# Interleaving neighbouring stages at their borders, and another set-up, in a linear-attention, windowed-attention and feed-forward kernel

**Trace summary.** How to read it: one execution, slowest core, us unless ns; L and a number is a source line. 1 busy time by engine, 2 the same in 40 slices (tenths; PEclk the granted TensorE clock), 3 DMA queues, 4 the chain that set the end, 5 groups by cost and what they waited for, 6 DMA issues and landing times. The chain is left out here.

```text
span 1805.4 us, 54585 instructions
## 1 busy us (share of the span) xinstructions
PE 1683.2 (93%) x18244; PEld 1157.7 (64%) x18372; DVE 1446.0 (80%) x3283; ACT 1298.3 (72%) x3588; POOL 1036.9 (57%) x1015
## 2 busy tenths in 40 slices
PE   4999999958999999999979997999999999996997
PEld 2666666635777777777755664677777777764654
DVE  1777777768899999999957775899999999984997
ACT  3888888837988989898962223888989898983221
POOL 0333333327777777777743323777777777772564
PEclk9999999979999999999998998999999999998999
DMA  4111111121111111111113321111111111112343
GB/s 109 51 47 46 49 53 47 41 56 31 42 36 41 44 41 35 43 42 43 34 42 87 95 76 36 34 45 41 35 43 42 43 33 44 41 39 65 107 125 86
DMA packets 209335, 94.05 MB, mean 52 GB/s; under 512 B 90818, under 2 KB 200300, under 8 KB 209260
## 3 DMA queue, kind: packets, MB, share of 16 engines
q1 hardware_dynamic: 209260, 93.09, 19.7%
HBM read 51.03 MB, written 25.23 MB: 42 GB/s over the span
## 5 line engine op out<-in xcount | busy, mean ns | idle before, releaser
L821 ACT ACTIVATE pr<-banks,nb,rr 128x128 f32<-128x128 f32 x1024 | 455.8, 465 | 4.8 <-DVE nb L890 4.8
L726 POOL TENSOR_TENSOR rr<-ss,half_neg 128x16 f32<-128x16 f32 x128 | 374.3, 2924 | 19.0 <-POOL ss L723 17.0
L743 POOL TENSOR_TENSOR pr<-pr,rl 128x512 f32<-128x512 f32 x256 | 266.1, 1040 | 101.3 <-DVE rl L852 101.3
L860 DVE TENSOR_REDUCE ss<-sq 128x16 f32<-128x1024 f32 x128 | 156.1, 1220 | 76.6 <-ACT sq L770 63.8
L821 ACT ACTIVATION_READ_ACCUMULATOR pr<-banks,nb,rr 128x1 f32 x1024 | 217.4, 212 | 0.0
L1190 ACT ACTIVATE f_g<-banks,b_s 128x512 f32<-128x512 f32 (+1 forms) x96 | 65.8, 686 | 199.8 <-PE banks L1274 190.6
L868 DVE TENSOR_REDUCE mx<-banks 128x8 f32<-128x1024 f32 x128 | 156.0, 1218 | 8.2 <-PE banks L992 7.4
L370 POOL TENSOR_SCALAR a_ve<-a_mv 128x2 f32<-128x2 f32 x96 | 21.1, 220 | 232.0 <-DVE a_mv L381 228.9
L949 PE MATMUL banks<-ident,pr 128*128 128x128 f32 x1024 | 140.8, 280 | 5.9 <-POOL pr L743 5.9
L734 POOL TENSOR_TENSOR krot<-ka,rr 128x512 f32<-128x512 f32 x128 | 133.4, 1043 | 22.4 <-POOL rr L726 11.7
L812 ACT COPY pT<-banks 128x512 f32<-128x512 f32 x128 | 75.0, 586 | 96.1 <-PE banks L949 96.1
(11 more groups left out here) (124 smaller groups left out, 4250.5 us busy)
## 6 DMA issues: line engine op xcount, KB each, us to landing
ve<-vt SPq DMA_DIRECT2D x128, 128.0 KB, 2.2
hs<-y_d SPq DMA_DIRECT2D x128, 64.0 KB, 1.9
yt<-y_d SPq DMA_DIRECT2D x64, 128.0 KB, 2.1
y_d<-yn SPq DMA_DIRECT2D x64, 128.0 KB, 2.0
f_h<-y_d SPq DMA_DIRECT2D x128, 64.0 KB, 2.0
f_y<-y_d SPq DMA_DIRECT2D x64, 128.0 KB, 2.2
xa<-in_L_attn_x SPq DMA_DIRECT2D x32, 128.0 KB, 2.1
xr<-in_L_attn_x SPq DMA_DIRECT2D x32, 128.0 KB, 2.3
```

The lines of the kernel that those rows point to most:

```text
L726: nc.gpsimd.tensor_tensor(rr[:, r, :], ss[:, r, :], half_neg[:], ALU.pow).then_inc(T["rr"], 1)
L743: nc.gpsimd.tensor_tensor(pr[:, e], pr[:, e], rl[:, e].unsqueeze(2).broadcast_to([P, UH, P]), ALU.mult).then_inc(T[("ne", "no")[e]], 1)
L821: a = nc.scalar.activation(pr[:, e, j, :], bank[e][:, j * P:(j + 1) * P], ACT.Exp, bias=nb[:, X.t, UH * e + j:UH * e + j + 1], scale=rr[:, ...
L860: nc.vector.tensor_reduce(ss[:, 2 * X.p + X.t, :], sq[:].rearrange("p (h d) -> p h d", d=DH), AX.X, ALU.add).then_inc(T["ss"], 1)
```

**Starting point.**

| what | value |
|---|---|
| median of 3 runs | 1808.47 us (1808.35 to 1809.93) |
| the profiled execution | 1807.17 us, span 1805.4 us |
| mean granted TensorE clock | 0.979 |
| TensorE (PE) busy | 1683.2 us, 93% |
| VectorE (DVE) busy | 1446.0 us, 80% |
| ScalarE (ACT) busy | 1298.3 us, 72% |
| GpSimd (POOL) busy | 1036.9 us, 57% |

**Task.**

```python
def attn(x):                     # 16 heads of 8, 64 random features
    q, k, v = split_heads(x @ w_qkv.T)
    fm = lambda t: exp(t @ rf.T / sqrt(64) - norm(t))
    q, k = fm(q), fm(k)
    o = (q @ (k.T @ v)) / (q @ sum(k) + 1e-6)
    return merge_heads(o) @ w_out.T + b_out

def ffn(x):                      # 2 layers, 8 heads of 64, window 64
    for l in range(2):
        h = shift_token(x)
        q, k, v = split_heads(h @ wqkv[l])
        q, k = rotary_xpos(l2norm(q) * q_scale[l], l2norm(k) * k_scale[l])
        x = x + merge_heads(local_attention(q, k, v)) @ wo[l]
        h = layernorm(shift_token(x)) * ln_g[l] + ln_b[l]
        a, g = split(h @ w1[l] + b1[l])
        x = x + (a * gelu(g)) @ w2[l] + b2[l]
    return x

x = x + layernorm(attn(layernorm(x)))
return x + layernorm(ffn(layernorm(x)))
```

**Modification.** The common wait (phase_end) is gone. Each engine's program now holds blocks of both stages around a border: the last steps of the first stage (B+1 and B+2) stand before the first slots of the window stage, the last feed-forward step M before slot 1 of the next layer, and the first feed-forward steps (-3 to -1) among the last four window slots. Loads wait for the store of the batches that they read; two early projections of a window stage use other PSUM banks, and some waits on banks are added. In the set-up, the random features come in one load, are repeated, turned on TensorE and multiplied by a mask, in place of sixteen transposing loads; the first two x loads go ahead. The late loads come in steps 0 to 4 and their tables are made in step B-3.

```diff
 def setup_sync(sp):
-    sp.wait_ge(set_id, 1)
-    for g in range(4):
-        for h in range(4):
-            r = 32 * g + h * DIM_A
...
-                load(sp, rfb[r:r + DIM_A, h * FEAT:(h + 1) * FEAT], rf.rearrange("f d -> d f"))
+    for b in range(2):
+        sp.dma_start(xa[:, b], x[b:b + 1].rearrange("b (t p) d -> p (b t) d", p=P)).then_inc(A[f"x_in{b}"], 16)
+    load(sp, rf_raw[:, :], rf)
...
+    sp.wait_ge(set_id, 1)
 def setup_vector(dve):
...
-    nc.vector.tensor_scalar(rfa[:], rfb[:], FEAT ** -0.5, None, ALU.mult)
+    nc.vector.tensor_copy(rf_rep[:], rf_raw[:].unsqueeze(1).broadcast_to([FEAT, P // DIM_A, DIM_A])
+                          ).then_inc(set_rf, 1)
...
+    dve.wait_ge(set_ps, 5)
+    nc.vector.tensor_tensor(rfa[:].rearrange("p (h f) -> p h f", f=FEAT),
+                            bank[4][:, 0:FEAT].unsqueeze(1).broadcast_to([P, 4, FEAT]),
+                            hones[:, P:P + 4].unsqueeze(2).broadcast_to([P, 4, FEAT]), ALU.mult
+                            ).then_inc(set_done, 1)
 def setup_tensor(pe):
...
+    pe.wait_ge(set_rf, 1)
+    nc.tensor.transpose(bank[4][:, 0:FEAT], rf_rep[:].rearrange("f r d -> f (r d)"), ident[0:FEAT, 0:FEAT]
+                        ).then_inc(set_ps, 1)
 def steps(eng, step, between=None):
-    parts = {0: 0, 1: 1, 2: 2, B - 1: 3, B: 4}
...
-    for i in range(B - 3, B + 3):
+    for i in range(B - 3, B + 1):
         one(i)
 def t_sync(sp, l, i, p):
+    def stored(b):
+        if l == 0:
+            sp.wait_ge(A[f"out{b % 2}"], 32 * half_count(b))
+        else:
+            m = b // 2
+            sp.wait_ge(G[f"out{m % 2}"], 32 * (M // 2) * (l - 1) + 32 * half_count(m))
     def load_h(b, q):
+        if isinstance(b, int) and b < 2:
+            stored(b)
...
+def at(X, k):
+    return isinstance(X.x, int) and X.x == 2 * B * X.l + k
 def q_bank(X):
-    return bank[6 + X.t]
+    return bank[0] if at(X, 1) else bank[6 + X.t]
 def k_bank(X):
-    return bank[7 - X.t]
+    return bank[4] if at(X, 0) else bank[7 - X.t]
...
+def t_slots(eng, slot, ahead, behind):
+    for k in range(8):
+        ahead(k)
+        slot(k // 2, k // 2 % 2, k % 2)
     with eng.Fori(4, B - 2, 2) as i:
+        for k in range(4):
+            slot(i + k // 2, k // 2, k % 2)
+    for k in range(2 * B - 4, 2 * B + 4):
+        slot(k // 2, k // 2 % 2, k % 2)
+        behind(k - 2 * B)
...
+def f_step(parts, i, odd):
+    for f, d in parts:
+        k = i + d
+        if not (isinstance(k, int) and not 0 <= k < M):
+            f(k, odd=odd ^ (d % 2 == 1))
...
-def phase(eng, k):
-    eng.wait_ge(phase_end, k)
+def seam(eng, l, a_end, f_end):
+    def ahead(k):
+        if l == 0:
+            a_end(k)
+        elif k == 1:
+            f_end(l - 1)
+    return ahead
 @block.sync
...
+    def behind(l):
+        def one(k):
+            if k == -2:
+                for p in range(2):
+                    sp.wait_ge(T[f"out{p}"], 16 * (B // 2 * l + 4))
+                f_step(parts(l), -3, True)
+                f_step(parts(l), -2, False)
+            if k == 0:
+                f_step(parts(l), -1, True)
+        return one
...
 @block.vector
...
+    def a_end(k):
+        if k < 3:
+            a_dve(dve, B + 1, A1, odd=True, part=k)
+        if k == 3:
+            a_dve(dve, B + 2, A2, odd=False)
+    def f_end(l):
+        f_step(parts(l), M, False)
+    def behind(l):
+        def one(k):
+            if k in (1, 2):
+                f_step(parts(l), k - 3, k == 2)
+        return one
+    steps(dve, lambda *a, **k: a_dve(dve, *a, **k), lambda i: i == B - 3 and setup_late(dve))
 @block.tensor
...
-        phase(pe, 2 * l + 1)
-        t_steps(pe, halves(pe, l, t_pe))
-        phase(pe, 2 * l + 2)
+    def a_end(k):
+        if k == 1:
+            a_pe(pe, B + 1, A1, odd=True)
+    def behind(l):
+        def one(k):
+            if k == 2:
+                f_step(parts(l), -1, True)
+        return one
+        t_slots(pe, slot(l), seam(pe, l, a_end, f_end), behind(l))
+        f_steps(pe, parts(l))
+    f_end(L - 1)
```

More of the change, by code:

```diff
@@ L74, in norm_rows @@
             ones[32 * g + h * DIM_A:32 * g + (h + 1) * DIM_A, row] = 1.0
-    return neg, ones
+    own = np.zeros((P, 4), np.float32)
+    for p in range(P):
+        own[p, p // DIM_A % 4] = FEAT ** -0.5
+    return neg, np.concatenate([ones, own], 1)
 def build(nc, x, w_qkv, w_out, b_out, rf, wqkv, q_scale, k_scale, wo, ln_g, ln_b, w1, b1, w2, b2, out,
@@ L115, in build @@
         rfa = sb("rfa", [P, 4 * FEAT])
-        rfb = sb("rfb", [P, 4 * FEAT])
+        rf_raw = sb("rf_raw", [FEAT, DIM_A])
+        rf_rep = sb("rf_rep", [FEAT, P // DIM_A, DIM_A])
         rfn = sb("rfn", [P, 4 * FEAT])
-        hones = sb("hones", [P, P])
+        hones = sb("hones", [P, P + 4])
         wq_raw = sb("wq_raw", [P, 4, P])
@@ L142, in build @@
         set_ps = sem("set_ps")
+        set_rf = sem("set_rf")
         set_done = sem("set_done")
@@ L160, in setup_sync @@
         def setup_sync(sp):
-            sp.wait_ge(set_id, 1)
-            for g in range(4):
-                for h in range(4):
-                    r = 32 * g + h * DIM_A
-                    with nc.allow_non_contiguous_dma(reason="a 64x8 matrix, once"):
-                        load(sp, rfb[r:r + DIM_A, h * FEAT:(h + 1) * FEAT], rf.rearrange("f d -> d f"))
+            for b in range(2):
+                sp.dma_start(xa[:, b], x[b:b + 1].rearrange("b (t p) d -> p (b t) d", p=P)).then_inc(A[f"x_in{b}"], 16)
+            load(sp, rf_raw[:, :], rf)
             load(sp, wq_raw[:, 0:3, :], w_qkv.rearrange("(c p) i -> p c i", p=P))
             load(sp, wq_raw[:, 3, :], w_out)
+            load(sp, hones[:, :], ones_c.ap() if hasattr(ones_c, "ap") else ones_c)
             load(sp, rfn[:, :], neg_c.ap() if hasattr(neg_c, "ap") else neg_c)
-            load(sp, hones[:, :], ones_c.ap() if hasattr(ones_c, "ap") else ones_c)
             load(sp, bout[:, :], b_out.rearrange("(a d) -> a d", a=1).broadcast_to([P, D]))
+            sp.wait_ge(set_id, 1)
         def late_loads(sp, part):
+            if not 0 <= part <= 2 * L:
+                return
             if part == 0:
@@ L211, in setup_vector @@
         def setup_vector(dve):
-            nc.vector.memset(zrow[:], 0.0)
-            nc.vector.memset(rfb[:], 0.0).then_inc(set_id, 1)
+            nc.vector.memset(zrow[:], 0.0).then_inc(set_id, 1)
             nc.vector.memset(kvb[:], 0.0).then_inc(set_done, 1)
@@ L223, in setup_vector @@
                 nc.vector.tensor_copy(wT[:, c, :], bank[c][:, 0:P]).then_inc(set_done, 1)
-        N_SET = 2 + 1 + 4
+            dve.wait_ge(set_ps, 5)
[3 more added lines that the diff above has]
+                                    ).then_inc(set_done, 1)
+        N_SET = 2 + 1 + 5
         N_LATE = N_SET + 1 + 4 * L
@@ L396, in steps @@
         def steps(eng, step, between=None):
-            parts = {0: 0, 1: 1, 2: 2, B - 1: 3, B: 4}
             def one(i, odd=True):
                 step(i, Stages(i), odd=odd)
-                if between and isinstance(i, int) and i in parts:
-                    between(parts[i])
+                if between and isinstance(i, int):
+                    between(i)
             for i in range(-3, 5):
@@ L419, in a_sync @@
             p = par_of(i, odd)
-            if on.load:
+            if on.load and not (isinstance(i, int) and i < -1):
                 until(sp, A["xn"], i + 2)
@@ L438, in a_sync, with a_pool @@
                              ).then_inc(A[f"out{p}"], 16)
-        def a_pool(pool, i, on, odd=True):
+        def a_pool(pool, i, on, odd=True, part=None):
             p = par_of(i, odd)
             k = i - 2
-            if on.tail:
+            if on.tail and part in (None, 1):
                 inv_std(pool, a_ve2[:], a_rs2[:], a_mv2[:, :, 1], A["mv2"], k + 1, A["ve2"], A["rs2"])
+            if on.tail and part in (None, 2):
                 pool.wait_ge(A["yn"], k + 1)
@@ L512, in a_pe @@
                 pe.wait_ge(A["sq"], i + 1)
-                nc.tensor.matmul(bank[4][:], hones[:], a_sq[:], start=True, stop=True).then_inc(A["ss_ps"], 1)
+                nc.tensor.matmul(bank[4][:], hones[:, 0:P], a_sq[:], start=True, stop=True).then_inc(A["ss_ps"], 1)
             if on.tail:
@@ L575, in a_pe, with a_dve @@
                 m.then_inc(A["o_ps"], 1)
-        def a_dve(dve, i, on, odd=True):
+        def a_dve(dve, i, on, odd=True, part=None):
             p = par_of(i, odd)
@@ L580, in a_dve @@
             k = i - 2
-            if on.tail:
+            if on.tail and part in (None, 0):
                 dve.wait_ge(A["o_ps"], k + 1)
@@ L597, in a_dve @@
                 dve.sem_inc(A["xn"], 1)
-            if on.last:
+            if on.last and part in (None, 1):
                 l = i - 3
@@ L955, in project_v @@
                 passed_tile(pe, T["qs"], X, 1)
+                if at(X, 0):
+                    if l == 0:
+                        pe.wait_ge(A["y"], B)
+                    else:
```

(135 more changed lines are left out.)

**Predicted.** TensorE was taken to bound loops and borders, so idle stretches were summed: set-up 9, attention to window 8, window to feed-forward 26, feed-forward to window 9, together 52 us off 1808.5, giving 1756 us (1742 to 1774).

**Effect.** Faster: a run takes 2.9% less time than it did.

| | before | after |
|---|---|---|
| median of 4 runs | 1809.2 us (1808.35 to 1810.05) | 1755.24 us (1754.25 to 1758.59) |
| ratio, 95% interval | | 0.9706 (0.9694 to 0.9717) |
| the profiled execution, its span | 1807.17, 1805.4 us | 1755.70, 1753.9 us |
| PE busy | 1683.2 us, 93% | 1674.9 us, 95% |
| mean granted TensorE clock | 0.979 | 0.991 |

A forecast was written before the change was run, and what follows sets the result against it.

The forecast's parts named there:

- Set-up: Before the loops: one load replaces sixteen issues of 10.61 us, two x loads move ahead; about 9 us gained.
- Attention to window stage: First border: load directly follows the last x1 store, transpose 13 us earlier, less 4 us and 1 us; about 8 us.
- Window to feed-forward: Two borders: loads, statistics and transpose in the drain remove the idle and part of the half-clock stretch; about 13 us each.
- Feed-forward to window: First transpose moves from 1098.75 to near 1091.5 us, while the last feed-forward batch ends, at a better clock; about 9 us.
- The strongest way to end slower: Loops: another phase lengthens each of 104 window slots by 0.55 us, costing 57 us, for 1813 us; chance of slower 0.03.
- the clock: Rival C, borders: half clock after each is their cost; fillers recover 20 us or more, 1789 us or less; no chance given.

**Why the prediction was right, and where a term was off.**

The main cause of the measured outcome is that TensorE waits much less in the set-up and at the four borders between stages. The two profiled executions differ by 51.5 us. TensorE's idle time fell from 122.2 to 79.0 us, which is 43.2 us of that; its busy time fell by the other 8.3 us, with the mean granted clock at 0.991 in place of 0.979. The stretches of the set-up and of the four borders are shorter by 9.3, 9.3, 12.5, 5.8 and 14.6 us; the looped stretches are equal to 0.1 us, 392.8 us for 48 window tiles and 77.9 us for 28 feed-forward gates.

The forecast added up idle stretches to 52 us, for 1756 us; the measured median is 1755.24 us. The mechanism held, but that the two lie within 1 us of each other is partly luck: one border fell 3.2 us short of its forecast, and the other pieces gave 2.7 us more than theirs. Single runs of the changed kernel lie between 1754.25 and 1758.59 us.

- **Set-up, about 9 us forecast: right.** One load for sixteen put VectorE's first work on the loads at 7.49 us in place of 17.11 us. The added copy, transpose and multiply took back a little; 9.3 us were left. With the set-up alone the kernel took 1800.40 us, 8.2 us less than before.
- **Attention to window stage, about 8 us forecast: right, a little low.** The forecast was 13 us for the earlier transpose, less 4 us for VectorE's attention tail among the first slots, less 1 us for the later stages' tables. The transpose came 12.5 us earlier, once the set-up's 9.3 us are taken off. The 0.6 us that the tables cost where they now stand, in the attention stage, are already in that (the lead falls from 9.3 to 8.7 us behind them). 3.2 us were lost again in the first three window slots, and 9.3 us were left at the end of the border. That the attention tail on VectorE is what cost the 3.2 us was not tested.
- **Window to feed-forward, 13 us each forecast: right.** 12.5 and 14.6 us were measured. This is where the order of the blocks matters: with the early loads alone, and every engine finishing one stage before the next, these two borders gave 3.3 and 6.1 us. At the first of them the chain of statistics, scale, normalisation and transpose, 6.4 us from the last window addition to the first up-projection, then still ran with TensorE idle for most of it.
- **Feed-forward to window, about 9 us forecast: too large, 5.8 us measured.** The step that failed is that the window stage would start there "at a better clock". The transpose came 7.1 us earlier, beyond the lead from the parts ahead of it, much as forecast. But TensorE had run out of work at 1057.93 us and waited 2.70 us for the load, which the queue had issued behind two stores, at 1058.02 us. The mean granted clock then was 0.61 in the window from 1060 us, and the first projection pair took 2.08 us, as before the change. With the load issued ahead of those stores the pair took 1.12 us, the border gave 10.1 us, and the kernel took 1751.39 us.
- **The strongest way to end slower, another phase in the loops, with each looped window slot 0.55 us longer: it did not happen.** The looped stretches did not change.

Of the rivals, the clock was measured. With matmuls that nobody reads in the waits of the kernel before, the granted clock was 1.00 (2.4 GHz) behind the second border and 0.992 in the mean, against 0.991 in the changed kernel. Yet the kernel took 1803.95 us: 5.3 us came back, a tenth of the gain. The early loads without the mixed order were measured, too: 1773.33 us. So of some 54 us, about 8 are the set-up's (1800.40 us alone). Some 27 come with the early loads (1800.40 - 1773.33), with the common wait gone and the tables made sooner. Some 18 need the mixed blocks as well (1773.33 - 1755.24).

At the feed-forward to window border the mixed order as built brought nothing that can be seen. With the early loads alone that border gave 7.2 us, against 5.8 us with the change; unchanged borders, too, differ by up to 1.4 us between two traces. In the early-loads kernel the load landed while TensorE still had its last down-projection to do. In the changed kernel that down-projection stands behind the first window slot, and TensorE waits for the load ahead of it.

The Trainium skill, Perfetto Trace Analysis, section Optimization Strategy, says that interleaving regimes whose most-contended engine differs may help. In this case the busiest engine is TensorE in both stages, at 9 tenths or more in nearly every slice, so its condition is not what these traces show: what the mixing filled is TensorE's own idle time at the borders into the feed-forward stage, 9.2 and 8.5 us beyond the early loads. At the border out of it the trace shows no such gain. The Trainium skill, DMA: Bandwidth & Descriptors, section Rules for kernel authors, advises to issue a load early and to wait for it late. The trace agrees: one load moved ahead of two stores was worth 4.3 us at its border.

What stays open: what the changed kernel would gain if the last down-projection stood ahead of the first window slot, and why the granted clock falls at different places in traces of the same code. The second bears on why the set-up's lead, 9.4 us when it is changed alone, goes down to 6.5 us at borders that nobody touched; the cause of that was not shown.

**What to carry to other kernels.**

In this kernel a common wait between stages cost three things: the store and load that follow one another, the preparing chain of the next stage, and the clock behind it. Loads that wait for their own batch take away the first, here some 27 us. Blocks of the next stage in the drain of the old one take away the second. Here that paid 9.2 and 8.5 us where a preparing chain of 6.4 us stood ahead of TensorE, and 1.6 us or nothing at the other two borders. Then look at what stands ahead of the first load in the queue: one load put behind two stores cost its landing time and the clock after it, 4.3 us.

**What the runs showed that was not expected.**

A float matmul of 512 columns appears as two records: eleven of them as x22. In a row of 21 at full clock they took 18.2 us, 0.87 us each. A filler sized by the time of one record runs over by a factor of two; the kernel with it took 1829.07 us.

A short wait can be followed by a clock dip, but need not be. In the changed kernel 2.70 us of idle TensorE ahead of 1060.63 us are followed by a window with a mean granted clock of 0.61 and a projection of 2.08 us. Yet 2.65 us of idle ahead of 375.95 us, at the entry into the first window stage, are followed by a projection of 1.12 us, the duration at full clock.

The next costs at the borders are the loads into the window stages and the wait for GpSimd's scaled keys (krot). The loads cost 5.3 us in two waits, of which moving one load took away a half. The keys cost 6.0 us in the kernel before and more in the trace after (total us, times, longest us):

```profile
PE banks L974 <- POOL krot L755: 10.2, 5, 4.0
```

The timeline behind the feed-forward to window border, two lines before and two after, shows why:

```profile
1105.54 2.07 PE L1007 MATMUL banks<-wqkv_s,hT 128*128 128x512 f32 x2 [1.95 <-ACT hT L777]
...
1111.58 1.12 PE L949 MATMUL banks<-ident,krot 128*128 128x128 f32 x4 [1.40 <-POOL krot L734]
```

```profile
1067.92 1.13 PE L1039 MATMUL banks<-wqkv_s,hT 128*128 128x512 f32 x2 [0.35 <-ACT hT L802]
...
1074.71 1.11 PE L974 MATMUL banks<-ident,krot 128*128 128x128 f32 x4 [4.03 <-POOL krot L755]
```

Where the projection ahead runs at full clock, 1.13 us in place of 2.07, TensorE is ready sooner and waits 4.03 us for the keys in place of 1.40 us. The mixing is not needed for that: with the new set-up alone and with matmuls that nobody reads in the waits, the projection took 1.12 us and the wait there was 4.02 us. From the projection's start to the keys' transposes it is 6.0 us before and 6.8 us after, so at this place the better clock gave nothing.
